# A wait on SyncE, so that the value weights and every load behind them are issued once the query weights have landed

## The chip, the cores and the metric

One Trainium2 chip; the same program runs on 8 cores, four of the 32 graphs on each. The metric is the device time of the slowest core in microseconds. TensorE is PE here, VectorE DVE, ScalarE ACT, GpSimd POOL, SyncE SP.

## What is computed

Four graph layers follow each other, each with a residual and a layer norm, on x (256 nodes by 256 features a graph) and a weighted adjacency matrix. Only the head of the first layer matters for the change:

```python
query  = x @ Wq_w.T + Wq_b
keyt   = x @ Wk_w.T + Wk_b
value  = x @ Wv_w.T + Wv_b
weight = adj * exp(query @ keyt.T)
weight = weight / weight.sum(axis=2, keepdims=True)
x      = layernorm(x + weight @ value)
```

The other three layers (a diffusion with two hops, a hypergraph convolution with a hidden width of 512, and a mean over neighbours) start from that x.

## The kernel before

Everything of a core's four graphs stays on the chip; HBM is read once and the output written once. All matrix work is done with operands split into a high and a low part, three products for one. Each engine walks an order of steps that is written out by hand (`PE_ORDER`, `ACT_ORDER`, `DVE_ORDER`, `POOL_ORDER`, lines 38 to 72); `t:12` is step `t` for graphs 1 and 2. An engine runs its steps strictly in that order, and semaphores join the engines.

All loads are issued by SP, one after another, on one queue (line 241 for a graph's tile, line 244 for weights): Wkeyb, Wqb, xT of graph 0, WvT, xT of graphs 1 to 3, cols (a table of small columns), adjT of graphs 0 to 2, bv, x of graph 0, adjT of graph 3, the weights of layer 1, x of graphs 1 to 3, the weights of layer 2, and adj of the four graphs behind a wait for `xT_lo` (lines 249 to 277). A tile of a graph is 256 KB, cols 9.5 KB.

The head of the orders, with the lines by which the profile names them:

- PE: `warm_up` (L1033, products of ones), `fold_score` (L1026 in the profile; waits for both score loads, makes one matrix of the query and key weights), `fold_biases`, `fill` (L1045, products of ones), `t:0` (L1122, L1126, L1130), `v:0` and `v:1` (the values, L1013 and L1020), `fold_consts` (L1057, waits for `dots` 2), `sT:0` (the scores).
- ACT: `xT_hi:0` (L438), `score_hi` (L453), `value_hi` (L449, waits for WvT), `xT_hi:1`, `t_hi:0` (L487), `xT_hi:2`, `xT_hi:3`, then `v_hi:0`.
- POOL: memsets, then `xT_lo:0` to `xT_lo:3` (L316), the low parts of xT; each waits for its `xT_hi`.
- DVE: ..., `value_lo:0` (L663), `layer1_aw` (L691, L693, L695; three tiny operations in a row, the first of which waits for cols), `t_lo:0` (L777), `consts`, ...

`fold_consts` needs the result of L695, and what follows it on ACT (the exponent's bias) needs `fold_consts`.

Of the kernel before, what the change touches and what calls it, by code (L numbers as in the profile page):

```python
# [32 lines left out]
DMA = 16  # L33
# [48 lines left out]
def build_graph_stack(nc, A):  # L82
# [9 lines left out]
    with ctx:  # L92
# [6 lines left out]
        def sem(name):  # L99
            return ctx.enter_context(nc.semaphore(name))  # L100
# [83 lines left out]
        def tl(t):  # L184
# [43 lines left out]
        w = {name: sem("w_" + name) for name in """ld_score ld_cols ld_value ld_bv ld_layer1 ld_bk ld_layer2  ld_w3  # L228
            ones edges ident dots gam_w2 gam_sum beta_sum bk_sum score score_bias layer1 layer2
            value_hi col_hi col_ready value_ready qk_hi qk_ready qk_cols kw_hi s_hi layer1_ready w1_hi w1_lo w3_hi w3_lo  # L230
            w2_mid w2_hi w2_ready""".split()}
# [3 lines left out]
        @block.sync  # L235
        def _(sp):
            def tiles(ap):
                return ap.rearrange("(t p) n -> p t n", p=P)

            def load(dst, name, g, done):  # L240
                sp.dma_start(dst[g], A[name][g].rearrange("p (t n) -> p t n", n=N)).then_inc(done[g], DMA)  # L241

            def packed(done, dst, name):
                sp.dma_start(dst, A[name]).then_inc(w[done], DMA)  # L244

            def flat(ap):
                return ap.rearrange("p t n -> p (t n)")

            adj = [a[:, :, :] for a in adjT]
            packed("ld_score", flat(st_wkb), "Wkeyb")  # L250
            packed("ld_score", flat(st_wqb), "Wqb")
            load(xT, "xT", 0, ld_xT)
            packed("ld_value", flat(st_vT), "WvT")
            load(xT, "xT", 1, ld_xT)
            load(xT, "xT", 2, ld_xT)
            load(xT, "xT", 3, ld_xT)
            packed("ld_cols", cols[:, 0:LOADED], "cols")
            load(adj, "adjT", 0, ld_A)
            load(adj, "adjT", 1, ld_A)
            load(adj, "adjT", 2, ld_A)  # L260
            packed("ld_bv", bv_bc[:, :], "bv")
            load(x, "x", 0, ld_x)
            load(adj, "adjT", 3, ld_A)
            packed("ld_layer1", stage[2], "aVT_Wk0")
            packed("ld_layer1", stage[3], "Wk12")
            packed("ld_bk", bufb[2][:, :, :].rearrange("p t n -> p (t n)"), "bk01")
            packed("ld_bk", bufb[3][:, 0, :], "bk2")
            for g in range(1, G):
                load(x, "x", g, ld_x)
            packed("ld_layer2", flat(st_w13[:, :, :]), "W1T")  # L270
            packed("ld_layer2", flat(st_w2[:, :, :]), "W2T")
            packed("ld_layer2", b2_bc[:, :], "b2")


            for g in range(G):
                sp.wait_ge(s["xT_lo"], g + 1)
                load(xT, "adj", g, ld_N)


            sp.wait_ge(w["w1_lo"], 1)  # L280
            packed("ld_w3", flat(st_w3[:, :, :]), "W3T")

            for g in range(G):
                for t in range(NT):
                    if g == G - 1 and t == 1:
                        sp.wait_ge(s["out_other"], 1)
                    else:
                        sp.wait_ge(s["outp"], NT * g + t + 1)  # L290
                    sp.dma_start(tiles(A["out"][g])[:, t, :], O3[g][:, t, :]).then_inc(stored, DMA)
            sp.wait_ge(stored, DMA * G * NT)

        @block.gpsimd
        def _(pool):
# [48 lines left out]
            def norm4_end(_):  # L344
                pool.wait_ge(s["ve4"], 2 * G + 1)
                pool.tensor_tensor(rstd[G - 1][:, 1:2], veps[G - 1][:, 1:2], minus_half[:, 1:2], ALU.pow)\
                    .then_inc(s["rs_end"], 1)
# [58 lines left out]
            def layer2_w1_lo(_):  # L406
                pool.wait_ge(w["w1_hi"], 1)
                pool.tensor_tensor(w1_lo_[:, :, :], st_w1, w1_hi_[:, :, :].bitcast(F32), ALU.subtract)\
                    .then_inc(w["w1_lo"], 1)

            def layer2_gsum(_):

                pool.wait_ge(w["gam_w2"], 1)
                pool.tensor_tensor(gam_part[0], gam_w2[:, 0, :], gam_w2[:, 1, :], ALU.add).then_inc(w["gam_sum"], 1)
                pool.tensor_tensor(gam_part[1], gam_w2[:, 2, :], gam_w2[:, 3, :], ALU.add).then_inc(w["gam_sum"], 1)
                pool.wait_ge(w["gam_sum"], 2)
                pool.tensor_tensor(gam_part[0], gam_part[0], gam_part[1], ALU.add).then_inc(w["gam_sum"], 1)
# [1009 lines left out]
```

## Time and profile before

| | us |
|---|---|
| median of 3 runs (134.94 to 135.96) | 135.5 |
| the profiled execution | 136.68 |
| its span, first to last instruction, slowest core (core 0) | 133.9 |
| spans of the eight cores | 132.4 to 133.9 |
| PE busy on core 0 | 125.4 |

The span is what the rows further down divide; the execution's own time holds 2.8 us beside it. In the chain of work that ended last, each piece was released by the one before it. A DMA issue row of SP tells when SP issued a load, not when it landed; the time to landing stands in the list of DMA issues.

### The profile page before, as it was taken

How to read it: one execution, taken by the hardware profiler on the slowest of the kernel's cores; microseconds unless marked ns; L12 is line 12 of the kernel's file. 1: busy time of each engine (PE TensorE's matmuls, PEld its weight loads, DVE VectorE, ACT ScalarE, POOL GpSimd, SP SyncE). 2: the span in 40 equal slices, each digit the busy share in tenths (PEclk: the TensorE clock that was granted, in tenths of full speed). 3: DMA queues.
4: the chain of work that ended last, by engine and by line, in shares of the span. 5: the costliest groups of instructions: out<-in, count | busy, mean ns of one | idle time of the engine just before them, and what ended most of it. 6: DMA issues, size and time to landing. Idle time of an engine off the chain costs nothing.

```text
span 133.8 us, 2827 instructions; the slowest of 8 cores (132.4 to 133.9 us)
## 1 busy us (share of the span) xinstructions
PE 125.4 (94%) x964; PEld 120.8 (90%) x964; DVE 109.8 (82%) x357; ACT 94.1 (70%) x200; POOL 95.5 (71%) x121
## 2 busy tenths in 40 slices
PE   6999799998989999999999999999999999999950
PEld 6998799997988799889989999899999999999940
DVE  0066988999989999998598879999779699987991
ACT  3056499999969998978828469896786308769450
POOL 4038277179999693599887999999998677645241
PEclk9999999999999999999999999999999999999996
DMA  4899999920000400000000000000000000000224
GB/s 124 196 295 302 347 288 366 312 96 0 5 2 0 157 5 0 0 2 0 5 0 0 0 0 5 0 2 0 0 5 0 0 2 5 0 0 0 78 78 157
DMA packets 5341, 9.49 MB, mean 71 GB/s; under 512 B 720, under 2 KB 2128, under 8 KB 5328
## 3 DMA queue, kind: packets, MB, share of 16 engines
q1 hardware_dynamic: 5328, 9.32, 22.2%
q8 instruction: 7, 0.11, 0.3%
q14 instruction: 6, 0.05, 0.1%
HBM read 8.27 MB, written 1.05 MB: 70 GB/s over the span
## 4 chain that ended last, share of the span: by engine, by line
PE 73%; DVE 13%; DMA 5%; issue 3%; SPq 2%; POOL 2%; POOLq 0%; DVEq 0%
PE ps L1013 30%; PE ps L1020 17%; PE ps L1001 13%; DMA cols<-in_cols 5%; PE ps L1316 3%; PE ps L1177 3%; SPq L241 1%; PE ps L1165 1%; PE ps L1170 1%; DVE sm L754 1%; POOL edge L316 1%; DVE dots L693 1%; SPq L244 1%; DVE sm L764 1%; DVE dots L695 1%
## 5 line engine op out<-in xcount | busy, mean ns | idle before, releaser
L322 POOL TENSOR_TENSOR sm<-sm,minus_half 128x2 f32<-128x2 f32 (+1 forms) x16 | 12.7, 794 | 8.0 <-DVE sm L765 7.6
L316 POOL TENSOR_TENSOR feat<-rest,feat 128x512 fp32r<-128x512 f32 x12 | 15.9, 1332 | 1.8 <-ACT feat L438 1.7
L438 ACT ACTIVATE feat<-rest 128x512 fp32r<-128x512 f32 x12 | 7.4, 628 | 5.6 <-DVE rest L922 4.3
L1001 PE MATMUL ps<-wk_hi,feat 128*128 128x512 f32 x32 | 10.6, 398 | 0.0
L316 POOL TENSOR_TENSOR feat<-wide,feat 128x512 fp32r<-128x512 f32 x4 | 5.1, 1282 | 7.0 <-ACT feat L438 7.0
L768 DVE TENSOR_TENSOR val<-ps,val 128x512 fp32r<-128x512 f32 x12 | 8.2, 684 | 2.0 <-ACT val L438 1.8
L361 POOL TENSOR_TENSOR bufa<-bufa,adjT 128x512 f32<-128x512 f32 x4 | 5.2, 1295 | 6.0 <-ACT bufa L494 6.0
L1013 PE MATMUL ps<-feat,edge 128*128 128x256 f32 x64 | 9.4, 289 | 0.0
L1013 PE MATMUL ps<-val,edge 128*128 128x258 f32 x64 | 9.3, 287 | 0.0
L438 ACT ACTIVATE val<-ps 128x512 fp32r<-128x512 f32 x12 | 7.2, 604 | 2.5 <-PE ps L1020 2.5
L1013 PEld LDWEIGHTS ps<-val,edge 128*128 128x128 f32 x64 | 8.2, 189 | 0.1
L1013 PEld LDWEIGHTS ps<-feat,edge 128*128 128x128 f32 x64 | 8.2, 189 | 0.1
L1013 PE MATMUL ps<-w_hi,edge 128*128 128x258 f32 x32 | 8.1, 291 | 0.0
L586 ACT ACTIVATE wide<-ps,cols 128x256 f32<-128x256 f32 x16 | 6.3, 472 | 2.5 <-PE ps L1020 2.5
L369 POOL TENSOR_TENSOR wide<-wide,adjT 128x512 f32<-128x512 f32 x4 | 5.2, 1291 | 3.9 <-ACT wide L556 3.9
L1013 PE MATMUL ps<-w_lo,edge 128*128 128x258 f32 x32 | 7.9, 282 | 0.0
L1013 PE MATMUL ps<-feat,w_hi 128*128 128x256 f32 x32 | 7.8, 284 | 0.0
L316 POOL TENSOR_TENSOR edge<-adjT,edge 128x512 fp32r<-128x512 f32 x4 | 5.6, 1409 | 2.8 <-ACT edge L438 2.8
L1013 PE MATMUL ps<-feat,w_lo 128*128 128x256 f32 x32 | 7.6, 278 | 0.0
L438 ACT ACTIVATE edge<-wide 128x512 fp32r<-128x512 f32 (+1 forms) x8 | 6.7, 842 | 0.9 <-POOL wide L369 0.9
L1001 PEld LDWEIGHTS ps<-wk_hi,feat 128*128 128x128 f32 x32 | 6.0, 189 | 1.5
L438 ACT ACTIVATE feat<-wide 128x512 fp32r<-128x512 f32 x4 | 2.4, 629 | 6.1 <-DMA wide<-in_xT 6.1
(229 smaller groups left out, 489.2 us busy)
## 6 DMA issues: line engine op xcount, KB each, us to landing
wide<-in_xT SPq DMA_DIRECT2D x4, 256.0 KB, 7.2
adjT<-in_adjT SPq DMA_DIRECT2D x4, 256.0 KB, 7.6
wide<-in_x SPq DMA_DIRECT2D x4, 256.0 KB, 10.0
wide<-in_adj SPq DMA_DIRECT2D x4, 256.0 KB, 12.2
out_x<-bufa SPq DMA_DIRECT2D x8, 128.0 KB, 1.9
rest<-in_aVT_Wk SPq DMA_DIRECT2D x1, 512.0 KB, 8.4
rest<-in_Wk SPq DMA_DIRECT2D x1, 512.0 KB, 10.5
st_w<-in_W1T SPq DMA_DIRECT2D x1, 512.0 KB, 10.6
```

The lines of the kernel that those rows point to most:

```text
L316: pool.tensor_tensor(lo, full, hi.bitcast(F32), ALU.subtract).then_inc(s[done], 1)
L322: pool.tensor_tensor(rstd[g][:, ts], veps[g][:, ts], minus_half[:, ts], ALU.pow).then_inc(s["rs"], 1)
L361: pool.tensor_tensor(E0[g], E0[g], adjT[g][:, :, :], ALU.mult).then_inc(s["pT"], 1)
L369: pool.tensor_tensor(E1[g], E1[g], adjT[g][:, :, :], ALU.mult).then_inc(s["T"], 1)
L438: act.activation(hi, full, ACT.Copy).then_inc(s[done], 1)
L586: last = act.activation(R2[g][:, k, :], hidden(g, k), ACT.Relu, bias=b1_col[:, k:k + 1])
L768: dve.tensor_tensor(lo, full, hi.bitcast(F32), ALU.subtract).then_inc(s[done], 1)
L1001: last = pe.matmul(out, lhs(k, a), rhs(k, b), start=(k == 0 and m == 0), stop=(k == kt - 1 and m == 2))
L1013: pe.matmul(out, lhs(i, k, a), rhs(i, k, b), start=(i % per_bank == 0 and k == 0 and m == 0), stop=False)
L1020: last = pe.matmul(out, lhs(i, k, a), rhs(i, k, b), start=False, stop=((i + 1) % per_bank == 0 and k == kt - 1))
L1177: last = pe.transpose(bank(g, 0)[:, d, tl(j)], X[:, j, tl(d)], ident[:, :])
L1316: last = pe.matmul(out, feat[g][:, a, k, tl(j)], w3[b][:, k, :], start=(n == 0 and k == 0 and m == 0), stop=(alone and n == len(outs) - 1 ...
```

## The change

One line is added to SP's program: SP waits until both score loads have landed (two loads of 16 steps each on `ld_score`) before it goes on with WvT. Wkeyb, Wqb and xT of graph 0 are issued as before.

```diff
             packed("ld_score", flat(st_wkb), "Wkeyb")
             packed("ld_score", flat(st_wqb), "Wqb")
             load(xT, "xT", 0, ld_xT)
+            sp.wait_ge(w["ld_score"], DMA * 2)
             packed("ld_value", flat(st_vT), "WvT")
             load(xT, "xT", 1, ld_xT)
             load(xT, "xT", 2, ld_xT)
```

## Rows read from the trace of the kernel before

**Rows 1.** The page, the chain that ended last, shares of the span by engine:

```profile
PE 73%; DVE 13%; DMA 5%; issue 3%; SPq 2%; POOL 2%; POOLq 0%; DVEq 0%
```

**Rows 2.** The same chain in order of time, core 0: start us, us, what:

```profile
4.01 7.71 DMA cols<-in_cols
...
11.94 1.21 DVE dots L693
...
13.18 1.20 DVE dots L695
```

**Rows 3.** PE's waits from 14.5 us on, core 0: us in total, times, longest:

```profile
PE ps L1020 <- POOL edge L316: 0.6, 1, 0.6
```

**Rows 4.** Timeline of SP, core 0: start us, us of issuing, load:

```profile
1.17 0.42 SPq L244 DMA_DIRECT2D rest<-in_Wqb  x1
...
2.11 0.43 SPq L244 DMA_DIRECT2D w_bc<-in_WvT  x1
2.59 1.38 SPq L241 DMA_DIRECT2D wide<-in_xT  x3
4.01 0.43 SPq L244 DMA_DIRECT2D cols<-in_cols  x1
```

**Rows 5.** DMA issues, core 0: KB, us from issue to landing (Wk: layer 1's):

```profile
rest<-in_Wk SPq DMA_DIRECT2D x1, 512.0 KB, 10.4
...
rest<-in_Wkeyb SPq DMA_DIRECT2D x1, 258.0 KB, 3.1
rest<-in_Wqb SPq DMA_DIRECT2D x1, 258.0 KB, 3.8
w_bc<-in_WvT SPq DMA_DIRECT2D x1, 256.0 KB, 6.9
...
cols<-in_cols SPq DMA_DIRECT2D x1, 9.5 KB, 7.7
```

**Rows 6.** Tile wide (xT, x, adj), core 0; the shortest is xT of graph 0:

```profile
DMA to landing us min/median/max: 5.0/10.9/12.4
```

**Rows 7.** Windows of core 0: the last two numbers are DMA share and GB/s:

```profile
5.00:6.00 1.00, 1.00 (x6) 0.89 (x5) 0.00 (x0) 0.00 (x0) 0.00 (x0) 1.00 0.63 162
6.00:7.00 1.00, 1.00 (x8) 0.86 (x6) 0.00 (x0) 0.29 (x1) 0.00 (x0) 1.00 1.11 334
```

**Rows 8.** Timeline of ACT, core 0: start us, us, operation, idle time before it:

```profile
9.08 0.63 ACT L449 ACTIVATE v_hi<-w_bc 128x512 fp32r<-128x512 f32 x1 [0.94 <-DMA w_bc<-in_WvT]
9.87 0.63 ACT L438 ACTIVATE feat<-wide 128x512 fp32r<-128x512 f32 x1 [0.15 <-DMA wide<-in_xT]
...
11.12 1.15 ACT L438 ACTIVATE feat<-wide 128x512 fp32r<-128x512 f32 x2
...
23.74 1.75 ACT L458 ACTIVATE wk_hi<-rest 128x512 fp32r<-128x512 f32 x3
```

**Rows 9.** Timeline of POOL, core 0:

```profile
10.58 3.77 POOL L316 TENSOR_TENSOR feat<-wide,feat 128x512 fp32r<-128x512 f32 x3 [1.88 <-ACT feat L438]
```

**Rows 10.** Timeline of PE, core 0: the start of v:0, and fold_consts:

```profile
10.16 1.14 PE L1013 MATMUL ps<-v_hi,feat 128*128 128x258 f32 x8
...
14.41 0.38 PE L1057 MATMUL ps<-dots,ones 128*128 128x2 f32 x2 [1.19 <-DVE dots L695]
```

**Rows 11.** Timeline of DVE, core 2:

```profile
11.32 0.47 DVE L691 TENSOR_TENSOR cols<-cols 128x2 f32<-128x2 f32 x1 [0.69 <-DMA cols<-in_cols]
...
12.02 0.16 DVE L695 TENSOR_TENSOR dots<-dots 128x1 f32<-128x1 f32 x1
```

**Rows 12.** Timeline of POOL, core 2:

```profile
10.15 1.62 POOL L316 TENSOR_TENSOR feat<-wide,feat 128x512 fp32r<-128x512 f32 x1 [1.34 <-ACT feat L438]
12.70 2.54 POOL L316 TENSOR_TENSOR feat<-wide,feat 128x512 fp32r<-128x512 f32 x2 [0.93 <-ACT feat L438]
```

**Rows 13.** Timeline of PE, core 2: fold_consts:

```profile
13.97 0.28 PE L1057 MATMUL ps<-dots,ones 128*128 128x2 f32 x2
```

**Rows 14.** Spans of the cores: us, mean granted TensorE clock:

```profile
core 0: 133.9 us, clock 0.991
...
core 2: 133.2 us, clock 1.000
```

**Rows 15.** All waits from 12.2 us to the end, core 0, the longest in total:

```profile
POOL sm L322 <- DVE sm L765: 7.6, 8, 2.4
```

## What the change will do, forecast before it ran

> **What bounds the kernel now.** I read the chain of waits first, then what PE waited for, then the first 15 us engine by engine. Three quarters of the chain are PE's own work [rows 1]; after 14.5 us PE waits 0.6 us once for POOL and less for anything else [rows 3]. The list of all waits after 12.2 us has no DMA in it, its longest row being POOL's for DVE [rows 15]. So whatever delays PE's head is carried to the end, and the end can be read from the start of `fold_consts`: on core 0 it starts at 14.41 and the span is 133.9, on core 2 at 13.97 and 133.2 [rows 10, 13, 14]. The remainders are 119.5 and 119.2.
>
> What sets that start differs by core. On core 0 PE has idled 1.19 us before it, waiting for L695 [rows 10], and the chain goes back through L693 and L695 (1.2 us each) to the landing of cols at 4.01 + 7.71 = 11.72 [rows 2]. These two work on one or two numbers a partition. On core 2 the same L695 takes 0.16 us [rows 11]. The difference is POOL. On core 0 it runs `xT_lo:1` to `:3` back to back, 3.77 us from 10.58, so they end near 11.84, 13.09 and 14.35 [rows 9]; L693 ends at 13.15 and L695 at 14.38, each when a POOL operation ends. On core 2 POOL runs 10.15 to 11.77, pauses, and runs on from 12.70 to 15.24 [rows 12]; L691 took 0.47 us and ended at 11.79, when POOL paused, and the other two slipped through the pause. So each of the three DVE operations either takes 0.16 us or is held until the POOL operation beside it ends. PE on core 2 started `fold_consts` without waiting [rows 13].
>
> **The change part by part.** *The wait.* Wqb is issued at 1.17 and lands 3.8 later, at 4.97 [rows 4, 5]. SP then goes on at 5.0 rather than 2.11, so each of the loads behind it is issued 2.9 us later; cols at 6.9. SP has nothing else queued behind the wait than loads, and the stores at the end. The score loads and xT of graph 0 are ahead of the wait; I give them no gain, because they are at the head of the queue anyway and WvT lands only 4 us after Wqb [rows 4, 5]. A gain for xT of graph 0 would be worth nothing, since `t:0` is held by the folding before it on PE.
>
> *When the loads land.* Issue is not landing: WvT needs 6.9 us and cols 7.7, where the first load of an empty queue needs 3.1 and the second 3.8 [rows 5], the third 5.0 [rows 6]. In the queue before, 2.9 us of lateness at the issue is mostly time in which the load would have stood behind others. After the wait the queue is nearly empty, and I price the loads as a second burst:
>
> - WvT: 5.0 + 3.1 = 8.1, or 8.8 with the second load's 3.8. Before, 9.0. ACT starts on it at 9.08 and its product is needed by `v:0` at 10.16 [rows 8, 10]. Not late.
> - xT of graph 1: issued 5.5, plus 3.8 = 9.3. Before, 9.85 by ACT's wait [rows 8]. Not late.
> - xT of graph 2: issued 5.95, plus 5.0 = 10.95. ACT takes it at 11.12, behind `t_hi:0` [rows 8]. Just in time.
> - xT of graph 3: issued 6.4. Fourth of its burst, so between 5.0 and 6.9: 11.4 to 13.3. ACT wants it near 11.65.
> - cols: at the earliest it follows WvT as before, 11.72 - 9.0 = 2.7 behind it: 10.8. At the latest it follows xT of graph 3 at 13.3 by 0.7: 14.0. Before, 11.72.
>
> Which end? The first burst shows a hole: DMA moves 162 GB/s in the sixth microsecond and 334 in the next [rows 7]. The change makes a hole of its own, as nothing is left in the queue but xT of graph 0 when SP goes on, so I expect some of what the first burst lost to be lost again. I take the middle, 12.4, that is cols 0.7 us late, and keep both ends.
>
> *What lateness of cols costs.* On core 0, cols at 12.4 falls into `xT_lo:2`. L691 ends at 13.1, L693 at 14.35, L695 0.2 later; `fold_consts` starts near 14.6, 0.2 later than before. It doesn't cost 0.7, because what is lost is waiting on POOL that was lost before. On core 2 the same 0.7 brings cols to 12.0; L691, L693 and L695 need some 0.2 each and just fit ahead of 12.70. With 0.4 more, L693 is held to 13.97 and L695 to 15.24: `fold_consts` at 15.3 for 13.97, the span 133.2 + 1.3 = 134.5. If L691 is held as well, L695 ends near 15.45 to 15.65, the span 134.9. Beyond that the price hardly grows until the tiny operations run after POOL. The slowest of eight cores counts, and they stand at different points of this, so I take 134.7 for the span, 0.8 over 133.9. Bounds: 0 if cols lands by 11.7 everywhere, and 1.8 if xT of graph 3 comes at 13.3 and pushes the last `xT_lo` to 14.0 to 15.25, on cores that are already later than core 0.
>
> *The loads behind cols.* The queue stays about 1 us behind. Layer 1's weights are issued at 9.42, land 10.4 later at 19.8 and are used at 23.74 [rows 5, 8]: 3.9 us of cover. No other load behind cols shows in the waits either [rows 15]. I price them at 0; with that cover gone the price would be the lateness itself, at most 2.9.
>
> *Sum.* 133.9 + 0.8 = 134.7 for the span. The profiled execution took 136.68, 1.2 over the median of 135.5; on the scale of the runs the forecast is 135.5 + 0.8 = 136.3.
>
> *A rule that speaks against the change.* cols shows how an early issue is used: its 7.7 us to landing lie under work that PE does anyhow [rows 2, 5]. The Trainium skill, "DMA: Bandwidth & Descriptors", section "Rules for kernel authors", says to issue a transfer early and to wait for its semaphore late, so that its fixed cost overlaps with compute. Read strictly, the change gives up that overlap for every load behind the wait; this is the third rival below, priced from rows.
>
> **The rivals.** *Hidden.* The second burst runs without a hole and cols lands by 11.7 on all cores. For it: the 334 GB/s that a full queue moves [rows 7], and the 2.7 us from WvT to cols before. Against it: the hole in the first burst. Time 135.5.
>
> *Faster.* WvT and xT of graph 1 come 0.5 us earlier, `xT_lo:1` ends near 11.3 on core 0, and cols comes at 11.1 or earlier: the three tiny operations then run in the pause before `xT_lo:2` (11.84), as on core 2. `fold_consts` would start when PE is ready, 14.41 - 1.19 = 13.2, and core 2's 133.2 would be the slowest span: 0.7 less, 134.8. It decides at a landing of cols that is 0.6 us earlier than now, near the early end of the bounds.
>
> *All loads late by the whole 2.9 us.* WvT lands at 11.9; `v:0` starts at 12.65 for 10.16. xT of graph 1 at 12.75 starts POOL at 13.4, and its three operations end at 17.2; cols at 14.6 then meets them and L695 ends at 17.2 to 17.4. `fold_consts` near 17.4, 3.0 later: 138.5. For it: the chain names the issues and cols [rows 2]. Against it: the 3.1 us of a load on an empty queue.
>
> **How the numbers follow.** The collision at cols, my forecast, gets 0.58; hidden 0.22; faster 0.08; all late 0.12. The time is that of the first, 136.3. The range leaves out the faster case and the one with all loads late, 2 in 10 together: from 134.9, under the hidden case's 135.5 by what its runs scatter, to 135.5 + 1.8 = 137.3. A measurement can tell about 1% from no change, that is 134.15 to 136.85. Slower by more than that are the case of all loads late, 0.12, and the part of the forecast above 1.35, for which I give 0.10. The faster case ends inside the 1%; 0.04 is left for more than it. So 0.04, 0.74, 0.22.
>
> **What would show it.** Right: SP's issue of WvT moves to about 5.0, ACT's `value_hi` starts at 8.2 to 8.9, PE's `v:0` near 10.2 as before; L691 starts at 12 to 13, and on some cores other than 0 the operations L693 or L695 take over 1 us with PE idle before L1057. The span stays at the start of L1057 plus 119.2 to 119.7. Wrong: PE idle before `v:0` (loads issue-bound), L691 starting at 11.7 or earlier (no lateness, or a gain), a DMA in the waits after 15 us, or a span that doesn't follow L1057.

## The result: 2.3% slower, and the time was lost behind the head

The changed kernel takes 1.0228 times the time of the kernel before, with a 95% interval of [1.0169, 1.0287]. Its runs were 138.92 and 138.70 us, against a median of 135.73 for the kernel before on the same chip. Two more runs, at 148 us, had two cores at a mean granted clock of 0.83 to 0.84, their other six spanning 134.9 us at most; the ratios here and below leave such runs out, and those over 1.5% above the fastest of the same kernel. So the 2.3% rests on two executions, each with a core above 136.5 us. The forecast was 136.3 with a range to 137.3. From L254 on the changed kernel's line numbers are one higher: L1058 is the old L1057.

Spans and mean granted clocks of the cores in the profiled execution of 138.92 us, to hold against [rows 14]:

```profile
core 0: 134.3 us, clock 0.993
core 1: 136.9 us, clock 0.977
...
core 4: 134.9 us, clock 0.995
core 5: 134.8 us, clock 0.992
```

Core 0 stands near where the forecast put it (14.6 + 119.5 = 134.1), 0.4 us over before. Core 1, which was one of the fast ones before (132.5), now ends last, at a lower clock than the rest. Its chain of waits is again mostly PE's own work, as in [rows 1]:

```profile
PE 78%; DVE 15%; issue 3%; POOL 2%; POOLq 0%; DVEq 0%
```

The chain before, that of core 0, had 5% DMA; this one has none. No load released anything on the path of the core that ends last. A load is behind the loss all the same, as the second place below shows: it moves a POOL operation on top of DVE operations, and this chain has that as DVE's own time. The loss falls into two places.

**The head, as forecast.** The timeline of SP on core 0 (start us, us, load), to hold against [rows 4], and below it the DMA issues with their time to landing, against [rows 5]:

```profile
4.57 0.33 SPq L244 DMA_DIRECT2D w_bc<-in_WvT  x1
...
6.37 0.43 SPq L244 DMA_DIRECT2D cols<-in_cols  x1
```

```profile
w_bc<-in_WvT SPq DMA_DIRECT2D x1, 256.0 KB, 2.9
...
cols<-in_cols SPq DMA_DIRECT2D x1, 9.5 KB, 5.7
```

The loads are issued 2.4 to 2.5 us later, but WvT lands at 7.5, earlier than before (9.0), and cols at 6.37 + 5.7 = 12.1, 0.4 later. The timeline of core 0, engine by engine (ACT, DVE, POOL, PE), answers to [rows 8 to 10]:

```profile
8.48 0.62 ACT L450 ACTIVATE v_hi<-w_bc 128x512 fp32r<-128x512 f32 x1
10.23 0.63 ACT L439 ACTIVATE feat<-wide 128x512 fp32r<-128x512 f32 x1 [1.14 <-DMA wide<-in_xT]
...
12.13 0.16 DVE L692 TENSOR_TENSOR cols<-cols 128x2 f32<-128x2 f32 x1 [1.96 <-DMA cols<-in_cols]
12.33 1.22 DVE L694 TENSOR_TENSOR dots<-cols 128x2 f32<-128x2 f32 x1
13.59 1.18 DVE L696 TENSOR_TENSOR dots<-dots 128x1 f32<-128x1 f32 x1
...
10.94 3.81 POOL L317 TENSOR_TENSOR feat<-wide,feat 128x512 fp32r<-128x512 f32 x3 [2.58 <-ACT feat L439]
...
14.82 0.38 PE L1058 MATMUL ps<-dots,ones 128*128 128x2 f32 x2 [1.16 <-DVE dots L696]
```

POOL runs `xT_lo` without a pause, L694 and L696 are held by it for 1.2 us each, and `fold_consts` starts at 14.82 instead of 14.41. The span follows: 14.82 + 119.5 = 134.3.

**The statistics of graph 0, not forecast.** The steps that meet here: `xb` adds a bias to x (POOL), `pT` multiplies the scores by the adjacency matrix and `pT_lo` makes the low part of that (POOL), `pv` multiplies it by the values (PE), `layer1_bias` sums layer 1's key biases, `binv` is an inverse count for each node and `stats0` are the first layer norm's statistics (DVE). Now take core 1. The rest of its span, from `fold_consts` to the end, was 132.5 - 12.84 = 119.7 before and is 136.9 - 12.69 = 124.2 after. Its timeline before, POOL, DVE, then PE:

```profile
22.05 1.29 POOL L356 TENSOR_TENSOR wide<-wide,bv_bc 128x512 f32<-128x512 f32 x1 [1.34 <-DMA wide<-in_x]
...
26.77 1.15 POOL L322 TENSOR_TENSOR sm<-sm,minus_half 128x2 f32<-128x2 f32 x1 [0.76 <-DVE sm L765]
...
23.16 0.47 DVE L699 TENSOR_TENSOR bk_bc<-bufb 128x256 f32<-128x256 f32 x1
24.00 0.16 DVE L805 TENSOR_SCALAR sm<-sm 128x2 f32<-128x2 f32 x1
...
29.90 0.74 PE L1020 MATMUL ps<-val,edge 128*128 128x258 f32 x4 [0.67 <-POOL edge L316]
```

And after, the same engines in the same order:

```profile
22.79 1.30 POOL L357 TENSOR_TENSOR wide<-wide,bv_bc 128x512 f32<-128x512 f32 x1 [2.21 <-DMA wide<-in_x]
24.59 1.39 POOL L362 TENSOR_TENSOR bufa<-bufa,adjT 128x512 f32<-128x512 f32 x1 [0.49 <-ACT bufa L495]
28.62 1.15 POOL L323 TENSOR_TENSOR sm<-sm,minus_half 128x2 f32<-128x2 f32 x1 [2.63 <-DVE sm L766]
30.41 1.27 POOL L317 TENSOR_TENSOR edge<-bufa,edge 128x512 fp32r<-128x512 f32 x1
...
23.02 1.35 DVE L700 TENSOR_TENSOR bk_bc<-bufb 128x256 f32<-128x256 f32 x1
24.41 0.42 DVE L702 TENSOR_TENSOR bk_bc<-bk_bc,bufb 128x256 f32<-128x256 f32 x1
24.75 1.26 DVE L806 TENSOR_SCALAR sm<-sm 128x2 f32<-128x2 f32 x1
28.45 0.16 DVE L766 TENSOR_SCALAR sm<-sm 128x2 f32<-128x2 f32 x1
...
28.92 1.21 PE L1014 MATMUL ps<-val,edge 128*128 128x258 f32 x8 [0.74 <-ACT edge L439]
31.73 1.23 PE L1021 MATMUL ps<-val,edge 128*128 128x258 f32 x4 [1.60 <-POOL edge L317]
```

Read the second fence from the top. x of graph 1 lands 0.74 us later, so POOL's `xb:1` runs from 22.79 to 24.09. DVE's first bias sum (L700, part of `layer1_bias`) starts beside it and ends 0.3 us after POOL: 1.35 us for 0.47. The bias sums now end at 24.83, when POOL has begun its next operation, `pT:1`, and DVE's next one, two numbers a partition of `binv:2` (L806), is held by that: 1.26 us for 0.16, until 26.01. DVE's statistics of graph 0 (L766) end that much later, POOL takes them at 28.62 instead of 26.77, `pT_lo:1` stands behind that in POOL's order, and PE, which needs `pT_lo:1` for the low terms of `pv:1`, idles 1.60 us where it had idled 0.67. On cores 4 and 5 the same idle time is 1.59 us, with L700 held to 0.89 and 1.02 us.

The Trainium skill, "SBUF — State Buffer", section "Who interferes with whom", says that VectorE and GpSimd share a pair of ports that one instruction holds until it ends, for tensor_scalar in a two-port mode and for two SBUF inputs. These rows agree: each held operation ends within 0.3 us of a POOL operation's end.

Then something else happens on core 1. Windows of core 1 (busy us of PE, weight loads, DVE, ACT, POOL, then granted clock, DMA share, GB/s), before:

```profile
28.00:31.70 3.70, 3.03 (x26) 2.82 (x25) 3.55 (x12) 3.61 (x11) 3.70 (x4) 1.00 0.11 39
31.70:35.10 3.40, 3.40 (x31) 3.40 (x31) 3.23 (x16) 3.15 (x10) 3.21 (x5) 1.00 0.00 0
```

and after:

```profile
28.00:31.70 3.70, 1.39 (x10) 1.00 (x8) 3.53 (x15) 3.70 (x12) 3.00 (x4) 1.00 0.22 86
31.70:35.10 3.40, 3.37 (x15) 3.37 (x16) 2.81 (x10) 2.56 (x5) 3.14 (x3) 0.50 0.00 0
35.10:39.00 3.90, 3.90 (x34) 3.90 (x34) 2.71 (x14) 2.96 (x10) 3.72 (x5) 1.00 0.03 6
```

Right behind the two idle times the granted clock is 0.50, that is 1.2 instead of 2.4 GHz, and PE gets through 15 matmuls in a stretch in which it did 31. Then it is back at 1.00. Cores 4 and 5, with the idle time and without the fall, end 120.8 and 121.1 behind `fold_consts`; core 1 with it, 124.2. Not all of that is PE at half its clock. Here are PE's next waits on core 1, before, and then after, with the POOL and DVE operations beside the new one:

```profile
36.93 0.43 PE L1218 MATMUL ps<-ident,sm 128*128 128x128 f32 x2 [0.38 <-DVE sm L838]
43.03 0.40 PE L1187 MATMUL ps<-ident,sm 128*128 128x128 f32 x2 [0.21 <-issue]
```

```profile
40.77 2.41 POOL L409 TENSOR_TENSOR w_lo<-st_w,w_hi 128x1024 fp32r<-128x1024 f32 x1
41.19 2.02 DVE L949 TENSOR_SCALAR sm<-sm 128x2 f32<-128x2 f32 x1
...
40.27 0.43 PE L1219 MATMUL ps<-ident,sm 128*128 128x128 f32 x2 [0.38 <-DVE sm L839]
44.15 0.47 PE L1002 MATMUL ps<-wk_hi,feat 128*128 128x512 f32 x1 [0.81 <-DVE val L769]
47.66 0.40 PE L1188 MATMUL ps<-ident,sm 128*128 128x128 f32 x2 [0.47 <-issue]
```

PE reaches the low terms of `pv:1` 1.8 us later than before (31.73 for 29.90), L1219 3.3 later (40.27 for 36.93) and L1188 4.6 later (47.66 for 43.03). So on this core 1.8 us are lost by waiting, some 1.5 at the low clock, and 1.3 more at full clock: PE is now so late that DVE's L949, two numbers a partition, runs beside a long POOL operation and is held for 2.02 us, and PE waits 0.81 for the DVE operation behind it. This wait, 0.78 to 0.81 us, is on each of the seven cores with the fall at this place in the profiled executions of the changed kernel, e2, e3, e5 and e10, and on no other core of these.

### The profile page after: what moved, and what is told of

Read it like the earlier page. It is cut to its first block, busy times and chain, and to the rows that moved or that the text cites. A ratio compares the mean times of both kernels' runs of the same rounds, so it can differ in the third digit from the quotient of the medians.

```text
span 136.9 us, 2827 instructions; the slowest of 8 cores (133.1 to 136.9 us)
## 1 busy us (share of the span) xinstructions
PE 126.8 (93%) x964; PEld 121.9 (89%) x964; DVE 111.6 (82%) x357; ACT 94.4 (69%) x200; POOL 96.0 (70%) x121
## 4 chain that ended last, share of the span: by engine, by line
PE 78%; DVE 15%; issue 3%; POOL 2%; POOLq 0%; DVEq 0%
PE ps L1014 31%; PE ps L1021 17%; PE ps L1002 13%; PE ps L1317 3%; PE ps L1034 3%; PE ps L1178 3%; PE ps L1027 2%; DVE sm L949 1%; DVE sm L755 1%; DVE sm L765 1%; DVE bk_bc L700 1%; POOL edge L317 1%; DVE sm L806 1%; DVE sm L968 1%; DVE rest L964 1%
## 5 line engine op out<-in xcount | busy, mean ns | idle before, releaser
L1014 PE MATMUL ps<-feat,edge 128*128 128x256 f32 x64 | 10.3, 307 | 0.0
L1014 PE MATMUL ps<-val,edge 128*128 128x258 f32 x64 | 9.3, 288 | 0.7 <-ACT edge L439 0.7
L769 DVE TENSOR_TENSOR val<-ps,val 128x512 fp32r<-128x512 f32 x12 | 8.2, 684 | 1.9 <-ACT val L439 1.9
L1014 PEld LDWEIGHTS ps<-feat,edge 128*128 128x128 f32 x64 | 9.0, 207 | 0.1
L1021 PE MATMUL ps<-val,edge 128*128 128x258 f32 x32 | 5.7, 304 | 1.6 <-POOL edge L317 1.6
```

The lines of the kernel that those rows point to most:

```text
L769: dve.tensor_tensor(lo, full, hi.bitcast(F32), ALU.subtract).then_inc(s[done], 1)
L1014: pe.matmul(out, lhs(i, k, a), rhs(i, k, b), start=(i % per_bank == 0 and k == 0 and m == 0), stop=False)
L1021: last = pe.matmul(out, lhs(i, k, a), rhs(i, k, b), start=False, stop=((i + 1) % per_bank == 0 and k == kt - 1))
```

## The experiments

Two theories stood against each other at first: the time is lost at cols and the head (the prediction's own), or at x of graph 1. The experiments move one load at a time, with and without the wait. In the kernels that add or move a line ahead of them, line numbers are shifted by one or two.

**e1: x of graph 1 back in time.** The changed kernel, with x of graph 1 ahead of the key bias.

```diff
+            load(x, "x", 1, ld_x)
...
-            for g in range(1, G):
+            for g in range(2, G):
```

> The kernel with the wait, but x of graph 1 is loaded ahead of bk01 and bk2 instead of behind them, so that it lands no later than before. Theory (x of graph 1 late): xb:1 on POOL starts at 22.3 or earlier without waiting for a DMA, the bias sums on DVE take 0.4 us each, PE's idle time ahead of the low terms of pv:1 goes back from 1.6 to 0.6 us, the span is the start of fold_consts plus 119.2 to 119.7 on every core, the granted clock stays up, and the ratio to the kernel before is 1.000 to 1.006. Rival (cols late at the head): fold_consts starts no later than 14.8 as it did with the wait, yet the time stays at a ratio of 1.02. Rival (the wait itself, by a hole in the queue): 1.02 as well.

Measured: 1.0106 [1.006, 1.0151]; the profiled spans are 132.6 to 134.8, and every core's clock is 1.00 from 5 to 125 us. Timeline of PE on core 0, the last one:

```profile
15.22 0.38 PE L1059 MATMUL ps<-dots,ones 128*128 128x2 f32 x2 [1.35 <-DVE dots L697]
...
32.24 0.75 PE L1022 MATMUL ps<-val,edge 128*128 128x258 f32 x4 [0.64 <-POOL edge L318]
```

The second place is mended (0.64, as in [rows 3]); the late head stays, 15.22 and a span of 134.8, 0.9 over before. As a ratio it is 1.1%, more than the expectation and more than the profile shows: in three of the ten runs one core spans 136.1 us at a mean clock of 0.984 or 0.985. None of those was profiled; e11 and e12 show what it may be.

**e2: x of graph 1 late, without the wait.** The kernel before, with the x loads in another order.

```diff
-            for g in range(1, G):
+            for g in (2, 1, 3):
```

> The kernel before, without the wait; x of graphs 1 and 2 change places in the queue, so that x of graph 1 lands about 0.7 to 1.2 us later and nothing else at the head moves. Theory (x of graph 1 late): xb:1 waits for its DMA and starts near 23, it meets the bias sums on DVE, PE idles 1.1 to 1.6 us ahead of the low terms of pv:1 on several cores, these cores' spans are fold_consts plus 120 to 121 or more, and where PE waits a second time near it the granted clock falls; ratio 1.007 to 1.025. Rivals (cols late, or the wait itself): ratio 1.00, since neither is there.

Measured: 139.21, 135.62, 139.63, 138.97, against a median of 135.84 for the kernel before; in three of the four, one to four cores show a mean clock of 0.977 to 0.979, and these are the slow cores; the fourth, 135.62, is no longer than the kernel before. Timeline of core 0, POOL and PE, then a window of it:

```profile
23.24 1.49 POOL L356 TENSOR_TENSOR wide<-wide,bv_bc 128x512 f32<-128x512 f32 x1 [2.57 <-DMA wide<-in_x]
...
29.11 1.21 PE L1013 MATMUL ps<-val,edge 128*128 128x258 f32 x8 [0.73 <-ACT edge L438]
31.92 0.97 PE L1020 MATMUL ps<-val,edge 128*128 128x258 f32 x4 [1.61 <-POOL edge L316]
```

```profile
32.30:35.60 3.30, 3.30 (x18) 3.30 (x17) 2.94 (x11) 2.30 (x4) 3.30 (x3) 0.50 0.02 5
```

One late load, no wait in SP's queue, the same two idle times and the same fall, with a span of 137.1 on core 0. The second place needs only the lateness of x of graph 1.

**e3: cols back in time.** The changed kernel, with cols ahead of the wait.

```diff
             load(xT, "xT", 0, ld_xT)
+            packed("ld_cols", cols[:, 0:LOADED], "cols")
             sp.wait_ge(w["ld_score"], DMA * 2)
```

> The kernel with the wait, but cols is issued right behind xT of graph 0, ahead of the wait, and lands near 6.5 to 7. Theory (x of graph 1 late): fold_consts starts when PE is ready, 12.7 to 14.0, on every core, and yet the time stays above before, ratio 1.005 to 1.02, because xb:1 still comes about 1 us late and PE idles ahead of pv:1's low terms. Rival (cols late at the head): the loss goes, ratio 1.00 or below.

Measured: 1.0204 [1.0144, 1.0263]. `fold_consts` starts at 12.9 to 14.0 on all cores, 14.41 at the latest before, and it helps nothing: on core 6, where it starts at 13.33 and the span is 137.3 at a mean clock of 0.977, the timeline of PE has

```profile
32.11 1.23 PE L1021 MATMUL ps<-val,edge 128*128 128x258 f32 x4 [1.60 <-POOL edge L317]
```

So the step that the whole forecast was about, mended, gives nothing back while x of graph 1 is late.

**e4: both back in time**, e1 and e3 together, with the wait still there.

> The kernel with the wait and both moves: cols ahead of the wait, x of graph 1 ahead of bk01. Theory: fold_consts at 12.7 to 14.0, the rest 119.2 to 119.7, slowest span 133.2 to 133.7, ratio 0.993 to 1.000. If the wait costs by itself (a hole in the queue, PE's clock at the head), it stays above 1.005.

Measured: 0.997 [0.9941, 1.0]; spans 131.8 to 133.2, `fold_consts` at 12.6 to 13.7, and 119.2 to 119.7 behind it. Ahead of the low terms of `pv:1` PE idles 0.62 to 0.63 us on six cores and 1.07 on two.

The wait itself shows no cost; the lateness of two loads accounts for the whole loss. The parts don't add up (2.0% for x alone, 1.1% for cols alone, 2.3% together), since the slowest core counts and a core with a late head comes late to the second place as well, where x is then in time (core 0 after: `fold_consts` 14.82, and 0.63 idle before L1021).

**e5 and e6: the same moves without the wait.** The kernel before, with cols ahead (e5), and with both (e6).

> The kernel before, without the wait, with cols issued right behind xT of graph 0 and everything else in its old order. Theory: fold_consts starts when PE is ready, 12.7 to 14.0, on every core; the cores that were held at cols gain 0.4 to 0.7 us; x of graph 1 lands where it did, so pv:1 is as before; ratio 0.994 to 1.000. If the small packets of cols, now further ahead, make x of graph 1 land later, some cores idle longer ahead of pv:1 and the ratio is 1.000 to 1.01.

> As the kernel with the wait and both moves, but without the wait: cols behind xT of graph 0, x of graph 1 ahead of bk01. Tells what the wait costs by itself once its two victims are out of its way. Theory (the wait costs only through cols and x of graph 1): 0.994 to 1.000, the same as with the wait within 0.4%. Rival (the hole in the queue costs by itself): at least 0.5% faster than with the wait.

Measured: 1.0008 [0.9978, 1.0038] and 0.9989 [0.9956, 1.0023]. The medians of e4 and e6, with and without the wait, are 135.53 and 135.52, on two chips; their ratios overlap. The profiled execution of e5 was one of its long ones (138.03), with 136.2 us on core 0, where PE idles 1.60 us before L1020 and the granted clock is 0.56 from 31.10 to 34.30.

So without the wait, and with x where it always was, a core can slip into the second place: the kernel before stands close to that edge. Its own runs at 137 to 139 us among medians of 135.8 would fit, but were not profiled. Counted over all executions, a core of 136 us or more at a mean clock above 0.95 is in 10 of 12 where x of graph 1 alone is late (e2, e3, e10), in 2 of 20 of e4 and e6, and in 6 of 62 of the kernel before: the late load makes the fall frequent, and the early ones don't rule it out.

**e7 and e8: take the collision away.** If DVE's bias sums are the link, moving them behind `stats0:1` in DVE's hand-written order should help with x still late (e7, on the changed kernel), and gain on the kernel before with both loads early (e8).

```diff
-    ... z0:0 layer1_bias:0 binv:2 t_lo:2 stats0:0 layer1_lo:0
+    ... z0:0 binv:2 t_lo:2 stats0:0 layer1_lo:0
...
-    ... z0:1 stats0:1 binv:3 ...
+    ... z0:1 stats0:1 layer1_bias:0 binv:3 ...
```

> The kernel with the wait and the loads in the order of the change (cols late, x of graph 1 late); on DVE the two bias sums (layer1_bias) are moved from behind z0:0 to behind stats0:1, out of the way of xb:1. Theory (x of graph 1 hurts by holding DVE's chain up to stats0:0): xb:1 still starts near 23 and waits for its DMA, but stats0:0 ends some 0.8 us or more earlier than with the change, PE idles 0.7 us or less ahead of pv:1's low terms, no core's clock falls, and what is left is cols: ratio 1.003 to 1.011. Rival (lateness of the loads as such): 1.02.

> Without the wait; cols ahead, x of graph 1 ahead of bk01, and the bias sums behind stats0:1. Theory: beside fold_consts at 12.7 to 14.0, PE's 0.6 us ahead of pv:1's low terms goes or shrinks, the rest behind fold_consts falls from 119.3 to 118.6 to 119.0; ratio 0.988 to 0.996, below both kernels.

Measured: 1.0384 [1.031, 1.0457] and 1.0242 [1.0177, 1.0307]: both misses. With x still late, PE idles only 0 to 0.8 us before the low terms of `pv:1` and no clock falls there, which is what the link foretold. But PE gets new waits from 36 us on, the longest of them in this row of PE's timeline on core 0 of e7:

```profile
37.86 0.39 PE L1014 MATMUL ps<-wk_hi,feat 128*128 128x258 f32 x1 [1.57 <-DVE feat L769]
```

The sums take 0.4 us each there and are not held, but they push the last operation of `binv:3` (L816, two numbers a partition) beside a POOL operation, which holds it for 1.13 to 1.14 us on every core of e7, and L769 comes behind it.

**e9: the bias sums on POOL**, between `xb:1` and `pT:1`, on the kernel of e6.

```diff
-    ... pT_lo:0 xb:1 pT:1 norm0:0 ...
+    ... pT_lo:0 xb:1 layer1_bias:0 pT:1 norm0:0 ...
...
-                dve.tensor_tensor(bk_bc[:, :], st_bk[0], st_bk[1], ALU.add).then_inc(w["bk_sum"], 1)
+                pool.tensor_tensor(bk_bc[:, :], st_bk[0], st_bk[1], ALU.add).then_inc(w["bk_sum"], 1)
```

> Without the wait; cols behind xT of graph 0, x of graph 1 ahead of bk01, and the two bias sums done by POOL between xb:1 and pT:1, where POOL stood idle for 2 to 3 us, instead of by DVE ahead of stats0:0. Theory (DVE's chain up to stats0:0, and through norm0:0 the low terms of pv:1, set PE's last idle time): PE's 0.6 us there shrinks to 0.2 or less, the rest behind fold_consts falls from 119.3 to about 118.8; ratio 0.990 to 0.996. If POOL's sums hold the small DVE operations of binv:2 instead, the gain is eaten: 0.998 to 1.003.

Measured: 0.9983 [0.996, 1.0006], no gain. Timeline of core 0, DVE:

```profile
26.25 0.64 DVE L765 TENSOR_SCALAR sm<-sm 128x2 f32<-128x2 f32 x1
```

POOL now waits 2.06 us for ACT ahead of `pT:1`, which it runs from 25.59 to 26.86, and another tiny operation (L765) is held by it. PE's idle time ahead of the low terms of `pv:1` falls to 0.2 us or less on six cores, as the theory had it, and is 0.75 on cores 0 and 4. The collision moves along; it doesn't leave.

**e10: x of graph 1 last, without the wait**, the order 2, 3, 1. It puts x of graph 1 back by two places instead of e2's one, and asks whether the clock's fall belongs to the idle time.

> The kernel before, without the wait; x of graph 1 is loaded behind x of graphs 2 and 3, about 1.8 us later than before. Theory (x of graph 1 late): xb:1 starts near 24, meets the bias sums or binv:2 and pushes pT:1, PE idles 1.6 us or more ahead of the low terms of pv:1 on nearly every core, and the granted clock falls on more of them; ratio 1.02 to 1.04. Rival (the exact phase matters and a longer delay does less, since xb:1 then meets other operations): PE idles 1.1 us or less, ratio 1.00 to 1.01.

Measured: 138.45, 139.22, 136.31 and 139.0, against 135.94. On five of the eight cores PE idles 1.58 to 1.59 us, and on one of these the clock falls; the theory expected more of both. PE on cores 0 and 1 of the profiled execution, in that order:

```profile
28.88 1.22 PE L1013 MATMUL ps<-val,edge 128*128 128x258 f32 x8 [0.74 <-ACT edge L438]
31.70 0.58 PE L1020 MATMUL ps<-val,edge 128*128 128x258 f32 x1 [1.59 <-POOL edge L316]
...
28.92 1.23 PE L1013 MATMUL ps<-val,edge 128*128 128x258 f32 x8 [0.75 <-ACT edge L438]
31.72 0.51 PE L1020 MATMUL ps<-val,edge 128*128 128x258 f32 x2 [1.58 <-POOL edge L316]
```

The same stretch of the two as windows (core 0, then core 1):

```profile
31.30:34.60 3.30, 2.90 (x13) 2.91 (x14) 2.75 (x8) 2.45 (x7) 3.04 (x4) 0.50 0.00 0
...
31.30:34.60 3.30, 2.88 (x24) 2.88 (x25) 3.19 (x10) 3.16 (x8) 3.30 (x4) 1.00 0.02 5
```

The same idle times to 0.01 us, and one core falls while the other doesn't. Their spans are 136.7 and 134.2: the fall, with what follows from it, is worth 2.5 us. Level at L1020, core 0 reaches L1218 at 40.08 against 38.76, 1.3 us later by the low clock, and L1187 at 47.46 against 44.85, 2.6 later, by the third hold. The waiting is worth 1.5 to 2.0 us (core 1 ends 121.2 behind `fold_consts`, the cores of e4 119.2 to 119.7). What decides which core falls stays open.

**e11 and e12: keep PE busy.** The changed kernel, with 3 or 6 products of ones put into unused columns ahead of the low terms of `pv:1`. No load comes earlier; only PE's idle time is filled.

```diff
+                if g == 1:
+                    for _ in range(3):
+                        pe.matmul(ps[g][:, 0, 386:512], ones[:, :], ones[:, 0:126], start=False, stop=False)
```

> The kernel with the wait, and on PE three products of ones (some 0.7 us in all) ahead of the wait for the low part of graph 1's weights in pv:1, into columns that nothing reads; PE idled there 0.6 to 1.6 us. Nothing else changes: cols and x of graph 1 are as late as with the wait. Theory (the granted clock falls because PE idles there): no core, or fewer, shows a stretch at the lower clock; spans of 134.5 to 135.2 where PE still idles 0.9 us; ratio 1.008 to 1.016 for 1.023. Rival (the fall has another cause): a core's clock falls as before, span 136.5 or more, ratio 1.02 or above.

> As before it with six products (some 1.35 us): PE hardly idles there at all, at a price of up to 0.7 us on cores that idled only 0.6. Theory: no stretch at the lower clock on any core; all cores at fold_consts plus 120 to 121; ratio 1.010 to 1.016. Rival: the clock falls all the same, ratio 1.02 or above.

Measured: e11 took 137.35 and 136.57 against 135.92 (1.005 to 1.011), e12 1.0106 [1.0029, 1.0183]. On no core of either profiled execution did the clock fall at 31 us, but this tests the filling on one core only. In e11 no core's bias sum is held (0.41 to 0.42 us on all), so the second place doesn't arise. In e12 it arises on core 7 (L700 0.90 us, PE idle 0.74 and then 0.27 behind the products): there the clock stays at 1.00, as it did on core 1 of e10 without any filling. No run of the changed kernel without the products stands beside these. That the filling prevents the fall is therefore not shown; nor is it that half of the 2.3% is the clock, though the ratio fits it. The six products aren't free either: six of e12's cores end 119.9 to 120.1 behind `fold_consts`, against 119.2 to 119.8 on the cores of e11 without a fall. What is left in the profile is the head, with a fall of its own. Timeline of PE and windows of core 5 of e11, whose span of 135.6 at a mean clock of 0.983 is the longest:

```profile
14.72 0.38 PE L1058 MATMUL ps<-dots,ones 128*128 128x2 f32 x2 [1.76 <-DVE dots L696]
```

```profile
15.10:18.40 3.30, 3.30 (x17) 3.30 (x17) 3.23 (x19) 1.94 (x6) 0.00 (x0) 0.50 0.99 308
```

PE idled 1.76 us for the held L696, and the clock fell behind it; the rest is 135.6 - 14.72 = 120.9, 1.2 to 1.7 above the 119.2 to 119.7 of e4. In e12 core 6 did the same (1.73 us of idle time, 136.6 us). e1's long runs, at mean clocks of 0.984 and 0.985, would fit this.

## Why the prediction was wrong

*The wait and the loads at the head: right in kind, near in size.* SP went on at 4.57 (5.0 forecast), because Wqb landed 3.4 us after its issue, not 3.8. WvT landed at 7.5 (8.1) and ACT's `value_hi` began at 8.48 (8.2 to 8.9). cols came at 12.1 (12.4, between 10.8 and 14.0). xT of graph 1 was a miss: ACT waited 1.14 us for it and began at 10.23, where 9.3 was forecast; that put POOL's start at 10.94 for 10.58. PE's `v:0` began at 10.61, 0.45 later, but without a wait for the value weights: its folding products ahead had taken longer (3.28 us for 2.84), and why isn't settled.

*The collision at cols: right.* L694 and L696 were held 1.2 us each by POOL, as forecast; `fold_consts` began at 14.82 on core 0 (14.6 forecast). The share of the head in the span is 0.4 in the profiled execution of the changed kernel and 0.9 in that of e1; the forecast was 0.8. What it left out is that this idle time can lower the clock too (e11, e12).

*The loads behind cols: the step that failed.* The prediction said "No other load behind cols shows in the waits", and priced them at 0. For x of graph 1 that was wrong on two counts. First, it was read on core 0 alone, the slowest one. Before the change POOL already waited for x of graph 1 on core 1 (1.34 us, above) and on cores 2 to 6 (0.26 to 1.02); only cores 0 and 7, the two with the longest spans, show no such wait. On six cores the load's first user already stood waiting for it. Second, the price of its lateness isn't the lateness: 0.74 us at `xb:1` became 1.8 us at PE's low terms, since it moved a POOL operation on top of DVE's sums, and DVE's next operation on top of the next one of POOL. Two of the prediction's own signs of being wrong are there: a DMA in the waits after 15 us (2.21 us on POOL) and a span that doesn't follow L1057. e1 and e3 settle it: with cols mended and x late 2.0% stay, with x mended 1.1%.

*With that cover gone, "at most 2.9".* Not so either: core 1 lost 4.5 us behind `fold_consts`. The bound took the loss for a shift of one load; of the 4.5, some 1.5 us are PE at half its clock and 1.3 a third hold that the shift ran into. No rival had either.

*The rivals.* Hidden and faster needed cols at 11.7 and 11.1 or earlier, and didn't come (12.1 on core 0). All loads late gave 138.5, next to the 138.7 and 138.92 measured, but not by its mechanism: WvT landed 2.9 us after its issue, and `v:0` waited for nothing. Number and mechanism are two things to check.

*The rule against the change.* The Trainium skill, "DMA: Bandwidth & Descriptors", section "Rules for kernel authors", on issuing early and waiting late, was right in its sign, and the runs show how far it goes: of all the loads behind the wait, cols and x of graph 1 needed the early issue. With those two ahead no cost of the wait is seen (e4 against e6: 135.53 and 135.52).

## What to carry to other kernels

Before a load is priced at nothing, look for the wait of its first user on every core: here the slowest core is the one on which the load looked harmless. A lateness of a load should be followed through the engines that hold each other up (here DVE and POOL) to the next idle time of PE, and such an idle time counted three times: as waiting, as a clock that may fall behind it, and as a shift that can run into the next hold. A version with the loads in the right place (e4) is not told apart from the kernel before; no gain from ordering them shows here.

## What the runs showed of the chip

On some cores the granted clock fell from 1.00 to 0.50 behind idle times of PE of 1.6 to 1.8 us, at a cost of 1.3 to 1.5 us in the middle of the kernel (e10, the changed kernel) and 1.2 to 1.7 at its head (e11). In the middle 1.3 us came on top, as a hold of DVE that the shift ran into. The fall isn't certain: two cores with idle times equal to 0.01 us went different ways.

DVE operations on two numbers a partition take 0.16 us or, beside POOL, 1.26 and up to 2.02; a TENSOR_SCALAR with one input is held as well as a TENSOR_TENSOR with two.
